# Loading the MLP's weights in four pieces, with a new order of the steps

### What is the reference?

```python
# per layer; x: (4, 512, 256) float32, 16 heads of 16, context of 64 tokens, MLP width 1024
shift_a, scale_a, gate_a, shift_m, scale_m, gate_m = split(silu(cond) @ W_mod + b_mod, 6)
q, k, v = split((ln(x) * (1 + scale_a) + shift_a) @ W_qkv + b_qkv, 3)
x = x + gate_a * (softmax(q @ k.T / 4) @ v @ W_proj + b_proj)
qc = ln(x) @ W_qc + b_qc
kc, vc = split(context @ W_kvc + b_kvc, 2)      # layer 1 normalizes the context first
x = x + softmax(qc @ kc.T / 4) @ vc @ W_cproj + b_cproj
h = gelu((ln(x) * (1 + scale_m) + shift_m) @ W_mlp1 + b_mlp1)
x = x + gate_m * (h @ W_mlp2 + b_mlp2)
```

### What was edited?

`load mlp` gets a second index: pieces 0 and 1 are the two halves of `w_1`, pieces 2 and 3 the two halves of `w_2`, 512 KB each, and those who wait for the weights wait for all four. The pieces are steps of their own, and the whole list `STEPS` is another order of the same steps; shown are the lines with loads. In layer 1 only the first piece waits until layer 0 is done with the buffer.

```diff
 STEPS = """
-silu, load x 0, stat1 0, norm1 0, load cols 0, turn1 0, load const 0, load x 1, load mod_a 0, load qk 0, ident,
-load v 0, load rows 0, stat1 1, norm1 1, prep 0, turn1 1, xt 0, xt 1, sel 0, k 0, k_parts 0, q 0, q_parts 0, k 1,
-q 1, spread 0, spread 1, k_parts 1, v 0, spread 2, rows 0 0, spread 3, k_stack 1, q_parts 2, spread 4, rows 0 1,
-spread 5, q_stack 2, rows 0 2, v 1, load ones 0, load mod_b 0, load context 0, load kv 0, rows 0 3, spread 6,
...
-rows 3 2, values 0 2, values 0 3, take_u 0, rows 3 3, scores 1 2, rows 4 0, load pqc 0, load mod_a 1, turn_u 0,
-load mlp 0, scores 1 3, rows 4 1, values 1 0, values 1 1, rows 4 2, scores 2 0, values 1 2, rows 4 3, scores 2 1,
-max_row 3, values 1 3, take_u 1, rows 5 0, scores 2 2, fold_b 0, prep 2, values 2 0, values 2 1, load mod_b 1,
...
-rows 11 1, rows 11 2, k 4, turn_u 8, scores 9 0, k 5, k_parts 4, k_stack 4, scores 9 1, rows 11 3, v 3, scores 10 0,
-values 9 0, values 9 1, take_u 9, k_parts 5, max_row 11, scores 10 1, rows 12 0, values 10 0, k_stack 5, rows 12 1,
-rows 12 2, prep 5, load mlp 1, rows 12 3, values 10 1, take_u 10, turn_u 9, rows 13 0, rows 13 1, scores 11 0,
...
+silu, stat1 0, load x 0, stat1 1, norm1 0, load cols 0, load const 0, load x 1, norm1 1, turn1 0, prep 0, sel 0,
+load mod_a 0, load qk 0, load v 0, load rows 0, load ones 0, load mod_b 0, load context 0, xt 0, turn1 1, xt 1, k 0,
+k_parts 0, q 0, q_parts 0, k 1, q 1, spread 0, spread 1, k_parts 1, v 0, load kv 0, spread 2, spread 3, rows 0 0,
+k_stack 1, q_parts 2, spread 4, spread 5, rows 0 1, ident, rows 0 2, spread 6, spread 7, rows 0 3, spread 8,
+spread 9, rows 1 0, v 1, rows 1 1, spread 10, max_row 0, load pqc 0, load mod_a 1, q_stack 2, load mlp 0 0,
+spread 11, load mlp 0 1, rows 1 2, scores 0 0, rows 1 3, prep 1, scores 0 1, rows 2 0, values 0 0, values 0 1,
+load mlp 0 2, rows 2 1, max_row 1, scores 0 2, rows 2 2, scores 0 3, rows 2 3, scores 1 0, rows 3 0, q_parts 1,
...
+values 2 3, scores 3 1, take_u 2, rows 6 0, scores 3 2, turn_u 2, rows 6 1, scores 3 3, values 3 0, max_row 5,
+values 3 1, values 3 2, load mlp 0 3, scores 4 0, fold_p 0, values 3 3, take_u 3, prep 4, scores 4 1, add_p 0,
+turn_u 3, rows 6 2, turn_o 0, rows 6 3, proj 0, rows 7 0, scores 4 2, values 4 0, load mod_b 1, values 4 1,
+scores 4 3, values 4 2, scores 5 0, norm2 0, turn2 0, rows 7 1, load qk 1, scores 5 1, cross_q 0, rows 7 2,
+scores 5 2, cross_rows 0 0 0, values 4 3, take_u 4, cross_rows 0 0 1, cross_rows 0 1 0, max_row 6, scores 5 3,
...
+rows 9 3, rows 10 0, fc2 1 1, stat1 3, k_stack 3, max_row 9, scores 8 1, rows 10 1, rows 10 2, values 8 0,
+values 8 1, load mlp 1 0, norm1 3, rows 10 3, scores 9 0, load mlp 1 1, turn1 3, xt 3, scores 9 1, rows 11 0, k 4,
...
+scores 13 0, rows 15 3, max_row 14, values 12 0, values 12 1, take_u 12, factors 12, load mlp 1 2, load mlp 1 3,
...
-        def load(e, what, i):
+        def load(e, what, i, q=0):
...
             elif what == "mlp":
-                if i:
+                if i and q == 0:
 
                     e.wait_ge(mo_full, ALL0)
-                ld(e, w_1, a[f"w1{i}"], ld_12[i])
-                ld(e, w_2, a[f"w2{i}"], ld_12[i])
+                if q < KC:
+                    ld(e, w_1[:, q], a[f"w1{i}"][:, q], ld_12[i])
+                else:
+                    half_of_2 = slice((q - KC) * MC // 2, (q - KC + 1) * MC // 2)
+                    ld(e, w_2[:, half_of_2], a[f"w2{i}"][:, half_of_2], ld_12[i])
...
             def fold_2(i, q):
...
-                e.wait_ge(ld_12[i], 32)
+                e.wait_ge(ld_12[i], 64)
...
                 elif step == "fc1":
...
-                        e.wait_ge(ld_12[LAYER_OF[c]], 32)
+                        e.wait_ge(ld_12[LAYER_OF[c]], 64)
```

More of the change, by code:

```diff
@@ L187 @@
 STEPS = """
-silu, load x 0, stat1 0, norm1 0, load cols 0, turn1 0, load const 0, load x 1, load mod_a 0, load qk 0, ident,
-load v 0, load rows 0, stat1 1, norm1 1, prep 0, turn1 1, xt 0, xt 1, sel 0, k 0, k_parts 0, q 0, q_parts 0, k 1,
-q 1, spread 0, spread 1, k_parts 1, v 0, spread 2, rows 0 0, spread 3, k_stack 1, q_parts 2, spread 4, rows 0 1,
-spread 5, q_stack 2, rows 0 2, v 1, load ones 0, load mod_b 0, load context 0, load kv 0, rows 0 3, spread 6,
-spread 7, spread 8, rows 1 0, spread 9, max_row 0, rows 1 1, spread 10, spread 11, rows 1 2, scores 0 0, rows 1 3,
@@ L193 @@
-q_parts 1, q_stack 1, prep 1, scores 0 1, rows 2 0, max_row 1, scores 0 2, rows 2 1, values 0 0, rows 2 2,
-scores 0 3, rows 2 3, scores 1 0, rows 3 0, q_parts 3, q_stack 3, values 0 1, rows 3 1, max_row 2, scores 1 1,
-rows 3 2, values 0 2, values 0 3, take_u 0, rows 3 3, scores 1 2, rows 4 0, load pqc 0, load mod_a 1, turn_u 0,
-load mlp 0, scores 1 3, rows 4 1, values 1 0, values 1 1, rows 4 2, scores 2 0, values 1 2, rows 4 3, scores 2 1,
-max_row 3, values 1 3, take_u 1, rows 5 0, scores 2 2, fold_b 0, prep 2, values 2 0, values 2 1, load mod_b 1,
@@ L218 @@
-values 9 0, values 9 1, take_u 9, k_parts 5, max_row 11, scores 10 1, rows 12 0, values 10 0, k_stack 5, rows 12 1,
-rows 12 2, prep 5, load mlp 1, rows 12 3, values 10 1, take_u 10, turn_u 9, rows 13 0, rows 13 1, scores 11 0,
-rows 13 2, max_row 12, rows 13 3, rows 14 0, scores 11 1, turn_u 10, rows 14 1, rows 14 2, values 11 0, values 11 1,
-take_u 11, max_row 13, rows 14 3, scores 12 0, rows 15 0, turn_u 11, rows 15 1, scores 12 1, values 12 0, max_row 14,
-scores 13 0, factors 12, factors 13, factors 14, rows 15 2, rows 15 3, scores 13 1, values 12 1, take_u 12, fold_p 1,
@@ L223 @@
[L223 to L227, removed]
@@ L228 @@
-cross_norm 2 1, cross_turn 3 0 1, cross_proj 2, cross_av 3, cross_norm 3 0, norm3 2, turn3 2, fc1 2 0, fc1 2 1,
-cross_norm 3 1, cross_proj 3, norm3 3, fc1 2 2, fc1 2 3, fc1 2 4, fc1 2 5, fc1 2 6, turn3 3, fc1 2 7, fc2 2 0,
-fc1 3 0, fc1 3 1, fc1 3 2, fc1 3 3, fc1 3 4, fc1 3 5, fc1 3 6, fc1 3 7, fc2 3 0
+silu, stat1 0, load x 0, stat1 1, norm1 0, load cols 0, load const 0, load x 1, norm1 1, turn1 0, prep 0, sel 0,
+load mod_a 0, load qk 0, load v 0, load rows 0, load ones 0, load mod_b 0, load context 0, xt 0, turn1 1, xt 1, k 0,
@@ new lines @@
+scores 1 1, q_stack 1, rows 3 1, q_parts 3, values 0 2, values 0 3, take_u 0, max_row 2, rows 3 2, prep 2,
+scores 1 2, rows 3 3, values 1 0, values 1 1, values 1 2, scores 1 3, q_stack 3, rows 4 0, rows 4 1, scores 2 0,
+turn_u 0, rows 4 2, scores 2 1, values 1 3, take_u 1, rows 4 3, max_row 3, values 2 0, rows 5 0, scores 2 2,
+turn_u 1, fold_b 0, rows 5 1, scores 2 3, prep 3, scores 3 0, rows 5 2, values 2 1, values 2 2, max_row 4, rows 5 3,
+values 2 3, scores 3 1, take_u 2, rows 6 0, scores 3 2, turn_u 2, rows 6 1, scores 3 3, values 3 0, max_row 5,
@@ new lines @@
+values 3 1, values 3 2, load mlp 0 3, scores 4 0, fold_p 0, values 3 3, take_u 3, prep 4, scores 4 1, add_p 0,
+turn_u 3, rows 6 2, turn_o 0, rows 6 3, proj 0, rows 7 0, scores 4 2, values 4 0, load mod_b 1, values 4 1,
+scores 4 3, values 4 2, scores 5 0, norm2 0, turn2 0, rows 7 1, load qk 1, scores 5 1, cross_q 0, rows 7 2,
+scores 5 2, cross_rows 0 0 0, values 4 3, take_u 4, cross_rows 0 0 1, cross_rows 0 1 0, max_row 6, scores 5 3,
+load v 1, cross_rows 0 1 1, values 5 0, values 5 1, values 5 2, rows 7 3, turn_u 4, cross_turn 0 0 0,
@@ new lines @@
+cross_turn 0 0 1, fold2 0 0, scores 6 0, values 5 3, take_u 5, cross_turn 0 1 0, cross_turn 0 1 1, scores 6 1,
+values 6 0, cross_av 0, cross_norm 0 0, max_row 7, cross_norm 0 1, scores 6 2, turn_u 5, scores 6 3, values 6 1,
+fold2 0 1, scores 7 0, add_p 1, values 6 2, fold2 0 2, values 6 3, take_u 6, scores 7 1, cross_proj 0, scores 7 2,
+values 7 0, turn_u 6, scores 7 3, load rows 1, load kv 1, load pqc 1, fold2 0 3, norm3 0, values 7 1, values 7 2,
+values 7 3, take_u 7, turn_u 7, turn3 0, turn_o 1, fc1 0 0, proj 1, fc1 0 1, fc1 0 2, fc1 0 3, norm2 1, fc1 0 4,
@@ new lines @@
+fc1 0 5, turn2 1, fc1 0 6, cross_q 1, fc1 0 7, fc2 0 0, cross_rows 1 0 0, cross_rows 1 0 1, fc2 0 1, stat1 2,
+cross_rows 1 1 0, cross_rows 1 1 1, sel 1, norm1 2, cross_turn 1 0 0, cross_turn 1 0 1, turn1 2, xt 2,
+cross_turn 1 1 0, cross_turn 1 1 1, k 2, cross_av 1, k_parts 2, q 2, cross_norm 1 0, cross_norm 1 1, q_parts 4, k 3,
+k_parts 3, q 3, v 2, q_parts 5, spread 12, cross_proj 1, spread 13, spread 14, rows 8 0, spread 15, spread 16,
+q_stack 5, norm3 1, spread 17, spread 18, turn3 1, spread 19, rows 8 1, rows 8 2, fc1 1 0, rows 8 3, rows 9 0,
@@ new lines @@
+fc1 1 1, rows 9 1, rows 9 2, fc1 1 2, max_row 8, fc1 1 3, fc1 1 4, fc1 1 5, fc1 1 6, fc1 1 7, fc2 1 0, scores 8 0,
+rows 9 3, rows 10 0, fc2 1 1, stat1 3, k_stack 3, max_row 9, scores 8 1, rows 10 1, rows 10 2, values 8 0,
+values 8 1, load mlp 1 0, norm1 3, rows 10 3, scores 9 0, load mlp 1 1, turn1 3, xt 3, scores 9 1, rows 11 0, k 4,
+max_row 10, rows 11 1, take_u 8, rows 11 2, k 5, k_parts 4, k_stack 4, values 9 0, v 3, k_parts 5, k_stack 5,
+values 9 1, take_u 9, rows 11 3, prep 5, rows 12 0, scores 10 0, rows 12 1, turn_u 8, rows 12 2, rows 12 3,
@@ new lines @@
```

(13 more changed lines are left out.)

### What did one profiled run look like?

How to read it: one execution, slowest core, us unless ns; L and a number is a source line. 1 busy time by engine, 2 the same in 40 slices (tenths; PEclk the granted TensorE clock), 3 DMA queues, 4 the chain that set the end, 5 groups by cost and what they waited for, 6 DMA issues and landing times.

```text
span 283.2 us, 4905 instructions; the slowest of 8 cores (270.3 to 283.2 us)
## 1 busy us (share of the span) xinstructions
PE 243.4 (86%) x1803; PEld 158.7 (56%) x1803; DVE 167.6 (59%) x344; ACT 115.5 (41%) x234; POOL 81.3 (29%) x180
## 2 busy tenths in 40 slices
PE   0489889999499999999989998998979988784996
PEld 0455555335245554557873675885854756533884
DVE  3425975887556659664138698427445976488400
ACT  2024224556156466664414414443422844252331
POOL 3725113052224230015850333102101294502200
PEclk9999998899979999999999999999798988999799
DMA  6900994127910030120000015001327000000000
GB/s 122 264 16 0 118 170 139 47 59 223 350 62 1 2 112 0 47 90 0 3 0 0 0 38 149 0 2 31 128 68 296 6 5 2 0 0 2 0 19 19
DMA packets 11506, 18.36 MB, mean 65 GB/s; under 512 B 1559, under 2 KB 8923, under 8 KB 10715
## 3 DMA queue, kind: packets, MB, share of 16 engines
q1 hardware_dynamic: 11483, 18.06, 23.6%
HBM read 14.12 MB, written 0.26 MB: 51 GB/s over the span
## 4 chain that ended last, share of the span: by engine, by line
PE 58%; DVE 19%; DMA 9%; issue 5%; SPq 4%; ACT 3%; POOL 1%; ACTq 0%; DVEq 0%; POOLq 0%
PE PB L1081 21%; PE A L1081 12%; PE R L1081 11%; PE OA L1081 9%; DVE nmax L823 6%; SPq L489 4%; DMA qst<-mrow 4%; DMA ada_a<-in_ada_a 3%; DVE cqt L949 2%; DVE cmax L932 2%; DMA kst<-kpart 1%; PE MI L1336 1%; DVE wide L933 1%; ACT ring L1028 1%; PE PB L1383 1%
## 5 line engine op out<-in xcount | busy, mean ns | idle before, releaser
L823 DVE TENSOR_REDUCE nmax<-R 128x1 f32<-128x512 f32 (+1 forms) x96 | 61.7, 684 | 21.0 <-PE R L1081 20.7
L1028 ACT ACTIVATE ring<-A 128x512 f32<-128x512 f32 x96 | 52.1, 595 | 38.1 <-PE A L1081 31.3
L1081 PE MATMUL R<-kst,qst 96*128 96x512 bf16 (+1 forms) x128 | 32.8, 334 | 4.9 <-DMA kst<-kpart 1.8
L1081 PE MATMUL A<-qst,kst 99*128 99x256 bf16 (+1 forms) x256 | 32.3, 256 | 4.8 <-DMA qst<-mrow 4.4
L1081 PEld LDWEIGHTS A<-qst,kst 99*128 99x128 bf16 x256 | 19.7, 102 | 18.5 <-DMA qst<-mrow 5.5
L1081 PE MATMUL OA<-ring,vaug 128*32 128x256 f32 (+1 forms) x512 | 29.8, 344 | 0.0
L642 POOL TENSOR_SCALAR mpart<-nmax 128x8 bf16<-128x8 f32 x16 | 3.2, 198 | 83.2 <-DVE nmax L823 51.2
L1081 PEld LDWEIGHTS R<-kst,qst 96*128 96x128 bf16 x128 | 10.8, 99 | 20.5 <-DVE nmax L823 7.9
L591 POOL TENSOR_SCALAR rstd<-mv 128x2 f32<-128x2 f32 (+1 forms) x12 | 2.3, 191 | 63.5 <-DVE mv L742 63.5
L1081 PEld LDWEIGHTS OA<-ring,vaug 128*32 128x32 f32 x512 | 13.1, 111 | 8.3 <-issue 5.6
L750 DVE TENSOR_SCALAR tok<-x,mv,rstd 128x256 f32<-128x256 f32 x20 | 9.3, 497 | 10.4 <-POOL rstd L592 10.3
(11 more groups left out here) (196 smaller groups left out, 445.7 us busy)
## 6 DMA issues: line engine op xcount, KB each, us to landing
w<-in_w SPq DMA_DIRECT2D x4, 1024.0 KB, 8.6
ada_b<-in_ada_b SPq DMA_DIRECT2D x2, 1024.0 KB, 9.5
qst<-qpart SPq DMA_DIRECT2D x24, 64.0 KB, 2.7
w_pqc<-in_pqc SPq DMA_DIRECT2D x2, 768.0 KB, 4.9
rowv<-in_rowv SPq DMA_DIRECT2D x2, 640.0 KB, 7.0
kst<-kpart SPq DMA_DIRECT2D x18, 64.0 KB, 2.5
ada_a<-in_ada_a SPq DMA_DIRECT2D x2, 512.0 KB, 7.9
w_qk<-in_qk SPq DMA_DIRECT2D x2, 512.0 KB, 6.7
```

The lines of the kernel that those rows point to most:

```text
L823: e.tensor_reduce(to, r, AX.X, ALU.max, negate=True).then_inc(s_max, 1)
L1028: e.activation(ring[:, m % RING, :], A[:, m % 2, :], ACT.Exp).then_inc(exp_done, 1)
L1081: return e.matmul(o, l, r, start=start, stop=stop, skip_group_check=True)
```

### What were the times without the change?

| what | value |
|---|---|
| time, median of 2 runs | 286.84 us (285.55 to 288.13) |
| profiled execution: its own time | 285.23 us |
| profiled execution: span of the slowest core (core 4) | 283.2 us |
| spans of cores 0 to 7 | 270.3, 278.8, 279.1, 277.2, 283.2, 273.7, 281.2, 276.1 us |
| granted TensorE clock of cores 0 to 7 | 1.000, 0.982, 0.976, 0.969, 0.964, 0.975, 0.970, 0.981 |
| busy on core 4: TensorE, VectorE, ScalarE, GpSimd | 86%, 59%, 41%, 29% of the span |
| chain that ended last: TensorE, VectorE, DMA, SyncE's queue | 58%, 19%, 9%, 4% |
| DMA: read from HBM over the span | 14.12 MB |

### Did it help?

The changed kernel takes 277.21 us (275.66 to 278.32, 11 runs); the kernel before, timed beside it, 286.03 us. Some executions are slower on the cores of one die, at a lower granted clock; the ratios, and the means over repeated executions further down, leave these executions out where nothing else is said.

What follows compares the result with a forecast made beforehand. TensorE's waits were taken to bound the kernel. Removing the 4.03 us wait and some clock loss was priced at 6.0 us: 286.8 - 6.0 = 280.8, rounded to 280.5 us, range 275.5 to 286.

Steps and rivals of the forecast that it cites:

- That the wait goes: Layer 0, before group 3's scores: with the queue free near 69 us, TensorE's 4.03 us standstill until 77.48 us goes.
- the queue has room around 36 us: SyncE's queue, layer 0: modulation, context and key weights move to the start, leaving room for the first three MLP pieces.
- The yardstick: Core 4's span with the wait minus core 3's, taken as without it: 283.2 - 277.2 = 6.0 us gain.
- The clock: Core 4, 78 to 110 us: granted 0.95 against core 3's 1.00; some of this loss goes with the wait.
- The rest of the new order: Everything but the moved layer 0 load: could not be priced, taken as even; layer 1's moved pieces counted as nothing.
- The way to a slower end: Delayed third-group query stacks and seventh row: two waits of 4 us each, less the 4 removed, give 291 us.

### Why was the prediction right in its direction, and where a step failed?

**The main cause.** Layer 0's MLP weights, 2 MB, used to be issued in SyncE's queue right ahead of group 3's row of maxima, and TensorE stood still until that row had landed: 1.4 to 5.9 us, depending on the core. In the new order three quarters of the load are issued 24 to 29 us earlier, and the gap is under 1 us on every core. With this load alone put back to its old place the changed kernel took 282.41 us and not 277.21. That is 5.2 of the 8.8 us; on cores 0 to 3 alone (two of the others ran in part at a granted clock of 0.81) the slowest core lost 4.1 us and the mean core 2.9. So this load is about half of the gain. The Trainium skill, in the section "Queues, rings and completion order" of "DMA: Bandwidth & Descriptors", says that "on each SDMA engine descriptors are consumed in ring order"; the trace agrees: a row of 6 KB was on the chain of waits for 8.49 us behind the two transfers of 1 MB. A later row on the same chain, issued at 117.50 us with nothing large in front of it, took 1.91 us.

**That the wait goes, and that the queue has room around 36 us: right.** The wait for group 3's row is gone on all cores, and TensorE's waits show none for any row in layer 0. The room was not there in the old order: with the MLP load alone moved early and everything else as before, the gap at group 3 was gone as well, but TensorE waited up to 1.6 us for group 1's row, and the kernel took 283.95 us (ratio 0.9898, 0.9756 to 1.004). The modulation, context and key weights still stood in that place there.

**The yardstick: wrong in its reading, near in its size.** The prediction took core 3 for a core that had not waited and set its span against core 4's: 6.0 us. But core 3 had stood 2.27 us in front of the same scores (its TensorE was busy 6.04 of 8 us, and that was to be seen), and no core was free of the wait. What the load's place is worth was measured as 4 to 5 us when it was put back in the new order, and as 2.3 us when it was moved alone in the old one. So 6.0 was too much, and that it came near is partly luck: it is a difference between two cores that had both waited. The sum itself gives 280.8 us; the forecast was put at 280.5.

**The clock: the loss did not go with the wait.** The prediction let the loss of granted clock behind the wait, 0.95 from 78 to 110 us on core 4, go with it. That stretch is indeed at 1.00 on cores 3 and 4, but from 70 to 78 us both are now granted 0.79. Core 4 before and core 3 after:

```profile
core 4: us, PE busy (x) PEld busy (x) DVE busy (x) ACT busy (x) POOL busy (x), PEclk, DMA share, GB/s
...
78.00:82.00 4.00, 4.00 (x27) 1.44 (x25) 2.04 (x4) 1.73 (x5) 0.00 (x0) 0.57 0.23 96
...
core 3: us, PE busy (x) PEld busy (x) DVE busy (x) ACT busy (x) POOL busy (x), PEclk, DMA share, GB/s
...
74.00:78.00 4.00, 4.00 (x30) 1.20 (x28) 2.32 (x4) 1.32 (x3) 0.00 (x0) 0.57 0.00 0
```

Before, the five cores that had waited 3.5 us or more fell to half clock at the end of the wait; the three that had waited up to 2.3 us did not. After, without any such wait, six of the eight fall, behind 16 products with one column each that now stand right ahead of these scores. An estimate of what that costs at most, from the granted clock between 64 and 112 us (its lack to 1, times the time): 1.5 us for the mean core before, 1.3 after, and 2.6 with the load put back late, where the products and the wait follow each other. In the two profiled executions the mean clock is the same, 0.977 and 0.976. Over repeated executions on one chip it rises from 0.970 to 0.981, and cores with an equal clock are still about 5 us faster. So the clock is a smaller part, and not by the step that the prediction named.

**The rest of the new order, counted as nothing: the step that failed.** The prediction took everything but the load's place as even. From group 8's maxima to group 15's output, in layer 1's self-attention, the mean core takes 53.1 us, not 57.4. Of these 4.3 us 1.2 are given back ahead of it and 1.4 in the tail, which leaves 1.7. With only this second half of the list renewed and layer 0 as before, the same stage took 53.9 us, and the kernel 282.46 us (ratio 0.9934, 0.9899 to 0.9969). That is of the size of what lies between the predicted 280.5 and the measured 277.2 us, together with the smaller loss to the clock and a kernel before that measured 286.03 and not 286.8 us; the shares of these were not separated. Which of the moves within layer 1 makes the stage shorter was not tried alone.

**The way to a slower end did not come about.** It supposed waits of 4 us each for the query stacks of the third group and for the seventh group's row. TensorE waits for no query stack on any core, and on the slowest core its waits for rows of maxima now sum to 1.9 us, the longest 1.4 (1.9 on core 4). That longest one is in layer 1: group 14's row is issued at 216.17 us, right ahead of the last two pieces of that layer's weights (216.92), and it is 3.43 us on the chain, where group 11's took 1.99. Whether the pieces behind it delay it was not tried. TensorE's waits of core 3 in the changed kernel, 174 to 232 us:

```profile
PE A L1086 <- DMA qst<-mrow: 1.9, 2, 1.4
```

**What stays open.** The new list was also tried in halves, renewed only up to the end of layer 0's self-attention or only from there on. By the times they gave ratios of 0.991 and 0.9934, together 1.6%, and the whole 3.1%. The single profiled executions nearly add up (the mean core's span falls by 4.1 and 0.8 us with the halves, by 4.5 with both), but over repeated executions the mean core gains 4.2 and 1.2 us with the halves and 7.5 with the whole. So the two do more together than apart, by about 2 us, for the mean core too; why was not found. Of the 3.6 us by which the late load lengthens the mean profiled span, the gaps over 1 us explain 1.4 and the lower clock beside them at most 1.3; the rest stays open, and no run holds the clock still.

### What carries over to other kernels?

Where one queue carries large weights and small rows that an engine needs soon, look for the small transfer with a long landing time and move the large one to where nothing waits behind it; cutting it into pieces was not needed (ratio to the kernel before 0.9732 with whole transfers, 0.9708 with pieces on the same chip, intervals overlapping). The queue's order and the engines' order belong together: the new order for SyncE's queue alone took 292.04 us and the new order for the other engines alone 300.15, worse than the 286 us of the old order for both. And do not take a faster core for an undisturbed one before its own row of waits has been read.

### What did the runs show of the hardware that was not expected?

The granted clock fell to half without a long idle time ahead of it. Core 4 of the changed kernel, stretches of TensorE and the others:

```profile
66.00:71.00 5.00, 4.82 (x41) 3.28 (x34) 3.93 (x11) 2.52 (x5) 2.22 (x6) 0.99 0.02 5
71.00:74.00 3.00, 3.00 (x22) 1.07 (x20) 1.47 (x5) 0.55 (x2) 0.00 (x0) 0.50 0.00 0
74.00:80.00 6.00, 5.88 (x60) 2.56 (x55) 4.79 (x11) 3.79 (x10) 2.08 (x5) 0.98 0.00 1
```

From 66 to 71 us TensorE is busy 4.82 of 5 us, and its waits from 56 to 71 us sum to 0.5 us (two waits for VectorE); then follow 3 us at 0.50, which is the lower of the two levels, 1.2 GHz. What stands just ahead are the 16 narrow products with one column each (`PB<-silu_c,ada_a`, 1.84 us from 68.92 here; on core 3 from 71.60, and its clock falls from 74 us). The products alone do not decide it: cores 0 and 5 of the same execution run them at 71.56 and 71.31 us and are granted 1.00 from 70 to 78 us. In the kernel before, where they start between 77.3 and 86.6 us, the clock fell behind them on core 1 alone (0.52 from 88 to 90 us). Whether they are the reason was not tried.
